# Last head kept compact for the second norm's moments, and two own parts split inside the gate stage

### Which function is being tuned?

```python
# layer 0, on the group-normalised x: 8 heads, xr = w_in . x
sim = (einsum('bhnd,bhmd->bhnm', q, k) + bias) * scale     # 1024 x 1024 per head
out = softmax(sim) @ v                                      # per head, 64 features
x = x + einsum('bhft,ch->bcft', out, w_out)
# layer 1, on gn(x): group means and variances over both inner axes
gate = sigmoid(einsum('bcnd,ed->bcne', gn(x), W) + b)
gated = gn(x) * gate
x = x + where(abs(gated) < threshold, 0, gated)
```

### What does the change do?

- DVE writes the last head's sum to a compact buffer u7, scales it twice: into the interleaved view of xrT (for the transposes) and into a compact o7c (for the moments). POOL copies the last head's part of yT to a compact y7 once the early moments have been read; the moments use o7c and y7.
- Own parts 0 and 1 alone are transposed in the bridge. Parts 2 and 3 are transposed in two halves, inside pieces 4 and 6 of the gate stage, through PSUM bank 7, and split inside pieces 5 and 7. Part 0 is copied and split by halves of 512 columns; part 1's rest is taken by halves as well.
- The gated and size buffers move from xrT to wqkL, because xrT is read until piece 6.

```diff
--- before.py
+++ after.py
@@ -51,6 +51,7 @@
 SW = 32 + 2 * NH
 SQBUFS = 8
 DVE_NORM = 4
+LATER_OWN = (4, 6)
 POOL_SQ = tuple(n for n in range(NT - 4) if n % 8 in (1, 3, 6) and n != 26) + (NT - 4, NT - 3)
 DVE_SQ = tuple(n for n in range(NT) if n not in POOL_SQ)
 
@@ -149,6 +150,7 @@
         mx = sb("mx", [P, TB], F32)
         osum = sb("osum", [P, TB], F32)
         zsum = sb("zsum", [P, 2, TB], F32)
+        y7_store = sb("last_y", [P, TB * NF], F32)
         one = sb("one", [P, 1], F32)
         zero = sb("zero", [P, 1], F32)
         spare = sb("spare", [P, 1], F32)
@@ -223,6 +225,8 @@
         olo = view(TB * NF).rearrange("p (k d) -> p k d", k=TB)
         zjunk = view(NF * (NH - 1)).rearrange("p (f h) -> p f h", f=NF)
         last7 = P32[0].rearrange("p (a k d) -> p a k d", a=2, k=TB)
+        u7, o7c = (P32[1][:, a * TB * NF:(a + 1) * TB * NF].rearrange("p (k d) -> p k d", k=TB) for a in range(2))
+        y7 = y7_store[:, :].rearrange("p (k d) -> p k d", k=TB)
 
 
         start_layout()
@@ -233,8 +237,9 @@
         oS = wqkH[:, :, :]
         Y = [yT[:, s, :] for s in range(YBUFS)]
         gate = [yT[:, YBUFS + s, :] for s in range(2)]
-        gated = [xrT[:, s, :] for s in range(2)]
-        size = [xrT[:, 2 + s, :] for s in range(2)]
+        spare_words = wqkL[:, :, :].rearrange("p a b -> p (a b)").bitcast(F32)
+        gated = [spare_words[:, s * CH:(s + 1) * CH] for s in range(2)]
+        size = [spare_words[:, (2 + s) * CH:(3 + s) * CH] for s in range(2)]
 
         ps = ctx.enter_context(nc.psum_tensor("ps", [P, 8, CH], F32))
 
@@ -283,7 +288,7 @@
         xo_ld = sem("own_x_loaded")
         ot_rdy, ot_copy, own_rdy, os_hi, os_lo = (sem(n) for n in ("o_transposed", "o_copied", "own_transposed", "o_parts_head", "o_parts_rest"))
         z_rdy, z_read = sem("z_ready"), sem("z_read")
-        o_last = sem("last_head_ready")
+        o_last, o7_rdy, y7_rdy = sem("last_head_ready"), sem("last_head_contiguous"), sem("last_y_contiguous")
         gl_dve, gh_act = sem("u_rest_vector"), sem("u_head_scalar")
         op_rdy, x1_done = sem("outproj_ready"), sem("x1_done")
         norm_rdy = sem("second_norm_ready")
@@ -676,17 +681,27 @@
                     pv(NH - 1, j, part)
 
             pe.wait_ge(o_last, 1)
-            for b in range(CB // 2):
-                for k in range(TB):
-                    mm = pe.transpose(bank(2 * b + k // 4)[:, (k % 4) * P:(k % 4 + 1) * P],
-                                      xrT[:, k, b * P:(b + 1) * P], ident)
+            for k in range(TB):
+                mm = pe.transpose(bank(k // 4)[:, (k % 4) * P:(k % 4 + 1) * P], xrT[:, k, 0:P], ident)
+            mm.then_inc(own_rdy, 1)
+
+            def later_own(half):
+
+                if half:
+                    pe.wait_ge(os_lo, 5)
+                else:
+                    pe.wait_ge(norm_rdy, 1)
+                for k in range(4 * half, 4 * half + 4):
+                    mm = pe.transpose(bank(7)[:, (k % 4) * P:(k % 4 + 1) * P], xrT[:, k, P:2 * P], ident)
                 mm.then_inc(own_rdy, 1)
 
             def outproj(cc, k):
 
                 n = cc * TB + k
-                if k == 0:
-                    pe.wait_ge(os_lo, cc + 1)
+                if cc == 0 and k % 4 == 0:
+                    pe.wait_ge(os_lo, k // 4 + 1)
+                elif k == 0:
+                    pe.wait_ge(os_lo, 3 if cc == 1 else 7)
                 if n >= 3:
                     pe.wait_ge(x1_done, n - 2)
                 for l, part in enumerate((KH, KL)):
@@ -701,16 +716,15 @@
             for k in range(TB):
                 outproj(0, k)
 
-
+            pe.wait_ge(os_lo, 3)
             for n in range(PIECES):
                 cc, e, a, z = piece(n)
                 s = cc % 2
                 if n >= 4:
                     pe.wait_ge(gate_rdy, n - 3)
-                elif n % 2 == 0:
-
-                    pe.wait_ge(os_lo, n + 2)
                 for k in range(TB):
+                    if k == 2 and n in LATER_OWN:
+                        later_own(LATER_OWN.index(n))
                     if k == TB // 2 and cc + 1 < NCH:
                         outproj(cc + 1, e)
                     if e == 0:
@@ -848,10 +862,16 @@
                 head(h - 1 if h else None, h, h + 1 if h < NH - 1 else None)
             load_table(ACT.Sqrt)
             o_rest(NH - 1)
-            for cc in range(NCH):
-                rows = slice(64 * (cc % 2), 64 * (cc % 2) + 64)
-                act.wait_ge(own_rdy, cc // 2 + 1)
-                nc.scalar.activation(oS[rows, cc, :], pair(2 * (cc // 2))[rows, :], ACT.Copy).then_inc(os_hi, 1)
+            act.wait_ge(own_rdy, 1)
+            for half in range(2):
+                nc.scalar.activation(oS[0:64, 0, half * CH:(half + 1) * CH], bank(half)[0:64, :], ACT.Copy).then_inc(os_hi, 1)
+            nc.scalar.activation(oS[64:P, 1, :], pair(0)[64:P, :], ACT.Copy).then_inc(os_hi, 1)
+
+            def later_head(half):
+                act.wait_ge(own_rdy, 2 + half)
+                for cc in (2, 3):
+                    rows = slice(64 * (cc % 2), 64 * (cc % 2) + 64)
+                    nc.scalar.activation(oS[rows, cc, half * CH:(half + 1) * CH], bank(7)[rows, :], ACT.Copy).then_inc(os_hi, 1)
             act.wait_ge(var_rdy, 2)
             nc.scalar.activation(tiny[:, 1, :], tiny[:, 0, :], ACT.Sqrt).then_inc(root_rdy, 1)
 
@@ -874,6 +894,8 @@
                 normalise(0, k)
             for n in range(PIECES):
                 cc, e, a, z = piece(n)
+                if n - 1 in LATER_OWN:
+                    later_head(LATER_OWN.index(n - 1))
                 if cc + 1 < NCH:
                     normalise(cc + 1, e)
                 act.wait_ge(mm_rdy, n + 1)
@@ -946,6 +968,10 @@
                 nc.gpsimd.tensor_tensor(wqkL[:, :, cols], wqk_in[:, :, cols], wqkH[:, :, cols], ALU.subtract).then_inc(wq_pool, 1)
             for h in range(NH):
                 head(h - 1 if h else None, h, h + 1 if h < NH - 1 else None)
+
+            pool.wait_ge(z_read, TB)
+            alone(pool)
+            nc.gpsimd.tensor_copy(y7, head_of(yT, NH - 1)).then_inc(y7_rdy, 1)
 
             def rest(cc, k):
                 if cc == 0:
@@ -1143,7 +1169,7 @@
                 nc.vector.tensor_tensor(Plo[j % 2], P32[j % 2], Phi[j % 2], ALU.subtract).then_inc(lo_done, 1)
 
             def o_out(h):
-                o = of_head(h)
+                o = of_head(h) if h < NH - 1 else u7
                 two = ps[:, 5:7, 0:3 * PVW].rearrange("p a (q v) -> p a q v", q=3)
                 one = ps[:, 7, 0:2 * PVW].rearrange("p (q v) -> p q v", q=2)
                 dve.wait_ge(olo_rdy, h + 1)
@@ -1213,15 +1239,16 @@
                 head(h - 1 if h else None, h, h + 1 if h < NH - 1 else None)
             p_rest(NH - 1, TB - 1)
             o_out(NH - 1)
-            o7 = of_head(NH - 1)
             dve.wait_ge(o_free, NH)
-            nc.vector.tensor_tensor(o7, o7, osum[:, :].unsqueeze(2).to_broadcast((P, TB, NF)), ALU.mult).then_inc(o_last, 1)
-
-            dve.wait_ge(o_last, 1)
-            nc.vector.tensor_reduce(so[:, :, NH - 1], o7, AX.X, ALU.add).then_inc(o_sum, 1)
-            step(nc.vector.scalar_tensor_tensor(out=last7[:, 0], in0=o7, scalar=GL7[:, 0:1], in1=head_of(yT, NH - 1),
+            nc.vector.tensor_tensor(of_head(NH - 1), u7, osum[:, :].unsqueeze(2).to_broadcast((P, TB, NF)), ALU.mult).then_inc(o_last, 1)
+            nc.vector.tensor_tensor(o7c, u7, osum[:, :].unsqueeze(2).to_broadcast((P, TB, NF)), ALU.mult).then_inc(o7_rdy, 1)
+
+            dve.wait_ge(o7_rdy, 1)
+            dve.wait_ge(y7_rdy, 1)
+            step(nc.vector.scalar_tensor_tensor(out=last7[:, 0], in0=o7c, scalar=GL7[:, 0:1], in1=y7,
                                                 op0=ALU.mult, op1=ALU.add))
-            step(nc.vector.tensor_tensor(last7[:, 1], last7[:, 0], o7, ALU.mult))
+            nc.vector.tensor_reduce(so[:, :, NH - 1], o7c, AX.X, ALU.add).then_inc(o_sum, 1)
+            step(nc.vector.tensor_tensor(last7[:, 1], last7[:, 0], o7c, ALU.mult))
             nc.vector.tensor_reduce(zsum[:, 1, :], last7[:, 1], AX.X, ALU.add)
             dve.wait_ge(o_sum, NH)
             step(nc.vector.tensor_tensor(sow[:, :, :], so[:, :, :],
@@ -1229,14 +1256,15 @@
             nc.vector.tensor_tensor(mom[:, 1, :], zsum[:, 0, :], zsum[:, 1, :], ALU.add)
             nc.vector.tensor_reduce(mom[:, 0, :], sow[:, :, :], AX.X, ALU.add).then_inc(mom_rdy, 1)
 
-            def own_rest(cc):
+            def own_rest(cc, half, count):
 
                 rows, rest = ((slice(64 * r, 64 * r + 64)) for r in (cc % 2, 1 - cc % 2))
-                dve.wait_ge(os_hi, cc + 1)
-                nc.vector.tensor_tensor(oS[rest, cc, :], pair(2 * (cc // 2))[rows, :], oS[rows, cc, :],
-                                        ALU.subtract).then_inc(os_lo, 1)
-
-            own_rest(0)
+                cols = slice(half * CH, (half + 1) * CH)
+                dve.wait_ge(os_hi, count)
```

(18 more changed lines are left out.)

### What did one profiled run look like?

One profiled execution on the slowest core, in us unless ns is written; L12 is line 12 of the kernel. 1 busy time (PEld: TensorE's weight loads), 2 busy tenths in 40 slices (PEclk: granted clock), 3 DMA queues, 4 the chain that ended last, 5 costly groups with the idle time before them and its releaser, 6 DMA issues.

```text
span 558.1 us, 8493 instructions; the slowest of 8 cores (555.4 to 558.1 us)
## 1 busy us (share of the span) xinstructions
PE 474.9 (85%) x3318; PEld 253.1 (45%) x3318; DVE 397.3 (71%) x585; ACT 309.7 (55%) x455; POOL 213.3 (38%) x138
## 2 busy tenths in 40 slices
PE   1959565779989897989898879669999999999996
PEld 0324233336565554545464557523444444444444
DVE  1578979989798898999989865897664444444324
ACT  3576714756768575858666686584343333333222
POOL 2544805524262524243434431013444444444122
PEclk9879787989999898989999999969999999999999
DMA  7999606980101010201001710000111111111111
GB/s 216 344 335 323 208 1 62 295 309 2 23 2 22 1 22 0 24 1 14 9 1 15 240 65 1 0 1 0 58 56 40 55 39 56 39 56 39 56 58 57
DMA packets 19848, 43.90 MB, mean 79 GB/s; under 512 B 7888, under 2 KB 8912, under 8 KB 18784
## 3 DMA queue, kind: packets, MB, share of 16 engines
q1 hardware_dynamic: 19232, 39.17, 23.6%
q10 hardware_dynamic: 576, 4.19, 2.4%
HBM read 34.93 MB, written 8.42 MB: 78 GB/s over the span
## 4 chain that ended last, share of the span: by engine, by line
PE 56%; DVE 29%; ACT 6%; issue 5%; DMA 2%; ACTq 1%; DVEq 0%; POOL 0%; SPq 0%
PE ps L719 29%; DVE area L1038 5%; DVE area L1143 4%; PE ps L540 4%; DVE mxp L1126 4%; PE ps L564 3%; PE ps L611 3%; ACT area L825 3%; PE ps L587 2%; PE ps L588 2%; PE ps L693 2%; DMA xT<-x 2%; DVE area L1117 2%; DVE area L1115 2%; PE ps L592 2%
## 5 line engine op out<-in xcount | busy, mean ns | idle before, releaser
L719 PE MATMUL ps<-area,WH 128*128 128x512 f16 (+1 forms) x528 | 152.9, 373 | 1.3 <-DVE area L1271 1.3
L919 POOL TENSOR_TENSOR area<-area 128x1024 f16<-128x1024 f32 x24 | 56.3, 2348 | 135.4 <-ACT area L825 135.4
L719 PE MATMUL ps<-area,WL 128*128 128x512 f16 (+1 forms) x264 | 98.4, 373 | 0.0
L825 ACT ACTIVATE area<-area 128x1024 f16<-128x1024 f32 x64 | 67.8, 1059 | 43.0 <-PE ps L613 42.5
L1126 DVE TENSOR_REDUCE mxp<-ps 128x1 f32<-128x512 f32 x128 | 82.7, 684 | 12.3 <-PE ps L567 10.5
L815 ACT ACTIVATE area<-ps 128x512 f32<-128x512 f32 x128 | 71.7, 596 | 18.0 <-PE ps L592 11.7
L719 PEld LDWEIGHTS ps<-area,WH 128*128 128x128 f16 x528 | 51.4, 98 | 61.1 <-DVE area L1271 2.7
L967 POOL TENSOR_TENSOR yT<-xrT,xT 128x512 f32<-128x512 f32 (+1 forms) x32 | 40.0, 1251 | 82.0 <-DVE xrT L1287 82.0
L611 PE MATMUL ps<-area 128*128 128x129 f16 x512 | 59.1, 222 | 8.2 <-DVE xrT L1156 6.6
L564 PE MATMUL ps<-area 112*128 112x512 f16 x128 | 49.8, 394 | 17.1 <-DVE area L1117 11.1
L1285 DVE TENSOR_TENSOR xrT<-area,yT 128x512 f32<-128x512 f32 (+1 forms) x33 | 29.7, 900 | 45.4 <-ACT yT L882 44.7
(11 more groups left out here) (159 smaller groups left out, 789.8 us busy)
## 6 DMA issues: line engine op xcount, KB each, us to landing
xT<-x SPq DMA_DIRECT2D x16, 1024.0 KB, 14.9
out<-yT SPq DMA_DIRECT2D x31, 256.0 KB, 2.5
xT<-W SPq DMA_DIRECT2D x2, 2048.0 KB, 20.4
xT<-x_own SPq DMA_DIRECT2D x4, 1024.0 KB, 24.6
xT<-x_own ACTq DMA_DIRECT2D x4, 1024.0 KB, 11.5
WL<-w_qk SPq DMA_DIRECT2D x1, 1792.0 KB, 16.3
area<-bias_vectors SPq DMA_DIRECT2D x16, 96.0 KB, 3.9
area<-bias_vectors SPq DMA_DIRECT2D x16, 48.0 KB, 4.6
```

Source lines behind the costliest of these rows:

```text
L719: mm = pe.matmul(bank(n % 4)[:, 0:z - a], wp[:, k, e * P:(e + 1) * P], gp[s][:, k, a:z], start=(k == 0 and l == 0), stop=(k == TB - 1 and ...
L825: nc.scalar.activation(Phi[j % 2], P32[j % 2], ACT.Copy).then_inc(hi_done, 1)
L919: nc.gpsimd.tensor_tensor(Plo[j % 2], P32[j % 2], Phi[j % 2], ALU.subtract).then_inc(lo_pool, 1)
```

### What were the times without the change?

| | |
|---|---|
| time, median of 3 | 560.63 us (560.4 to 560.99) |
| span of the profiled execution, slowest core | 558.1 us (cores: 555.4 to 558.1) |
| busy PE / PEld / DVE / ACT / POOL | 474.9 / 253.1 / 397.3 / 309.7 / 213.3 us |
| chain that ended last | PE 56%, DVE 29%, ACT 6%, issue 5%, DMA 2% |
| bridge and chunk 0, 360 to 381 us | DVE busy 20.0 of 21 us, PE 12.6, ACT 14.7 |
| gate stage, 381 to 558 us | PE busy 172.0 of 177 us |

### Did it help?

New time over old: 1.0029, so close to no change.

The changed kernel took 562.4 us (median of 9 runs, 561.04 to 564.11), the kernel before 560.75 us in the same comparison; the ratio is 1.0029, 95% interval 1.0015 to 1.0042. It is slower by 0.3%, about 1.6 us.

The account below looks back on a forecast made before the run. DVE was taken to bound the kernel until the gate's weights can run freely, PE afterwards. The terms -0.6 + 1.0 + 0.4 gave +0.8 us, so 561.4 us, in a range of 559.8 to 562.8 us.

Parts of the forecast that it names:

- likeliest case: Whole kernel: time within 0.2% of the kernel before, chance 0.48; slower by over 0.2% had 0.35, faster 0.17.
- the sum: Whole kernel: -0.6 us until the gate starts, +1.0 us for transposes, +0.4 us for POOL's copy, together +0.8 us.
- Savings ahead of the norm: Bridge, on DVE: compact operations save some 0.9 us net, halving part 0's first rest 0.5 us.
- Splits behind the norm: Between norm and gate, on DVE: part 0's second half costs 0.7 us, part 1 in two pieces 0.15 us more.
- Transposes in the gate: Gate, on PE: eight of sixteen transposes move in from the bridge, about 1.0 us more on the bound engine.
- POOL's copy: Last products: POOL's copy of y meets DVE's two subtractions of 2.47 us and slows them, put at 0.4 us.

### Why the prediction held its range and missed its likeliest case

The forecast was 561.4 us, no change beyond 0.2% as the likeliest case, in a range of 559.8 to 562.8 us; measured were 562.4 us and a ratio of 1.0029, whose interval reaches down to 1.0015. The direction of the sum (+0.8 us) was right, its size half of the measured 1.6 us. It was right in part by luck: the costs and savings that the sum names came to only +0.26 us where the clock was up, and most of the rest goes with a lower clock that the sum didn't have.

**The main cause.** The change saved 1.56 us ahead of the second norm on every core, and gave back more in three ways. First, POOL's new copy of y held up DVE's last two subtractions, 3.26 us instead of 2.47; on three of eight cores the longer pause of TensorE also brought its clock down during the last products, another 0.78 us, so that the copy cost 1.1 us a core. Second, the transposes moved into the gate took 0.88 us of the engine that bounds it. Third, the granted clock was 0.50 at the start of the gate on seven of eight cores instead of four of eight, 1.1 to 1.35 us on each such core. With the copy alone moved behind the subtractions, the time from DVE's last early-moment step (the last one before the last head's end) to the end was 205.0 us a core against 206.7 us with the copy where it was and 205.9 us in the kernel before, and the ratio to the kernel before was 0.9991 (0.9953 to 1.0029) instead of 1.0029 (1.0015 to 1.0042). With only PE's pauses behind the norm filled by matmuls that nobody reads, it was 205.6 us a core. With both taken away it took 204.6 us a core, 0.5 us less than the kernel before with its pauses filled too (205.1 us): the copy's collision and the lower clock are what turned a small gain a core into the measured loss. The totals of all executions agree: a core took 557.9 us on average in the changed kernel, 556.1 us with the copy moved, 556.7 us with the pauses filled and 555.8 us with both, against 556.7 us in the kernel before.

**Savings ahead of the norm: right.** The prediction took 0.9 us for the compact operations and 0.5 us for the halved first rest. The stretch from the last head's sum to the moments fell from 6.46 to 5.44 us (1.02), from the moments to the norm from 4.10 to 3.56 us (0.54).

**Splits behind the norm: the term was too large.** The prediction charged DVE with 0.85 us more until the gate starts, for the second half of part 0's rest and the longer part 1. With the clock up, the second projection of the gate stage starts 16.05 us after the norm instead of 15.90 us (385.11 less 369.21 in the kernel before), 0.15 us more. The chain of waits of the kernel before:

```profile
369.21 0.17 DVE nmr L1071
...
379.36 1.65 DVE area L1271
381.00 0.05 issue
381.05 4.06 PE ps L719 x18
385.11 0.43 PE ps L693 x2
```

DVE's last rest of chunk 0 (L1271 at 379.36) took 1.63 us by the timeline, beside a POOL operation from 379.30 us, and 0.69 us in the changed kernel, where it no longer ends last: a rest before it does.

**Transposes in the gate: right.** The prediction charged 1.0 us for the eight transposes moved into the gate; measured were two times 0.44 us on the chain. With the clock falls and the copy's collision taken away on both sides, the changed kernel takes 184.9 us from the norm to the last matmul, and with the transposes back in the bridge 184.0 us.

**POOL's copy: the mechanism was right, the term mis-sized.** The prediction put 0.4 us for it although its own rows gave 0.8 to 0.9 us for a subtraction beside POOL. The copy ended at 356.40 us and the first subtraction 1.01 us later, where such a subtraction takes 1.22 us, so DVE waited nearly until the copy's end; both subtractions and the last products follow each other, so the 0.79 us count in full, and with the copy behind them the two were back at 2.47 us. By the Trainium skill's page "SBUF — State Buffer", section "SBUF: two separate sides", VectorE and GpSimd share a pair of ports as an exclusive lock that a VectorE operation with two SBUF inputs needs against a GpSimd operation that reads SBUF, and the loser is blocked for the whole instruction. This case's trace agrees, in both directions: the copy itself took 1.44 us when it began beside DVE's two-input product sum and 1.10 us when it ran alone.

**The clock: the step that was missing from the sum.** The prediction had no term for it. The rows it read came from one core, on which the clock was up at the start of the gate. The other cores of the same run would have shown it: four of eight took 206.2 to 206.7 us instead of 205.0 to 205.6 us. On a core with the lower clock, PE and not DVE sets the start of the gate (twelve matmuls in 4.57 us), so there what DVE does behind the norm doesn't set the time. Twelve unread matmuls in PE's pauses kept the clock at 1.00 there on all eight cores and took the mean per core from 206.7 to 205.6 us in the changed kernel, and all eight cores of the kernel before came to 205.0 to 205.1 us with them. By the Trainium skill's page "TensorE: Matmul & The Clock Gate", section "Part 1: The HAM clock gate", the array runs at 1.2 or 2.4 GHz by how busy it has lately been. The traces of this stretch agree: the granted clock there was 0.50 or 1.00, and with the extra matmuls the fall was gone.

**How it adds up, per core.** With the clock up on both sides, and at the copy's shorter cost: -1.02 - 0.54 + 0.79 + 0.15 + 0.88 = +0.26 us; measured are 205.0 us before and 205.3 us after. The mean over the cores is +0.8 us: the clock during the last products adds 0.3 us and that behind the norm 0.5 us, and 0.3 us go off because the stretch behind the last matmul was shorter, for a reason not found. The slowest core went from one with the clock up (205.0) to one without (206.5), which is +1.5 us, near the 1.6 us of the runs.

**What stays open.** The slowest core of the changed kernel's profile also reached the changed code 1.0 us later than that of before (354.1 against 353.1 us), with nothing changed ahead of it; how much of that is chance isn't settled. Nor is why the fall behind the norm came on seven cores here, on four before, on eight with the transposes back, and on two, with another form on four, with the late copy: no experiment took one of the reordered splits alone. That the transposes missing in the bridge are the reason is excluded, since with them back all eight cores had it. The ratios of the total time can't tell the variants apart; the account rests on the stretches of one profiled execution each, and on the mean time of a core over all executions.

### What carries over to other kernels?

Before giving an idle engine a copy, look at what the neighbour does in the same microsecond: on a shared port a free engine's 1.1 us can cost the busy one nearly as much, and a later wait, here one line, may make it free. Where one engine paces another in the chain, read the granted clock on every core and not on the slowest alone, since the state of a few microseconds decides which engine ends last. Work moved from a pause into a stretch where its engine is the bound is paid in full there, and the saving on the other engine has to be larger than that.

### What did the runs show that was not expected?

Twelve matmuls whose results nobody reads made the changed kernel faster, by 1.1 us a core on average. And a pause of TensorE lengthened by 0.79 us cost 0.79 us on five cores, but 1.57 us on three of eight: from the last early-moment step to the sum of the last head they took 7.12 us instead of 5.55, as the products behind the pause ran at a granted clock of 0.50. Busy time by stretch of core 2 of the changed kernel (length, then busy us of PE, PEld, DVE, ACT and POOL with counts, clock):

```profile
351.00:353.00 2.00, 0.12 (x2) 0.12 (x3) 2.00 (x2) 1.98 (x2) 0.74 (x1) 0.98 0.00 0
353.00:355.00 2.00, 2.00 (x27) 2.00 (x27) 0.96 (x1) 0.42 (x2) 0.00 (x0) 0.50 0.00 0
```

PE is busy 0.12 us in the first, then busy throughout the second, at half its clock.
